# Frequency products between the block-Toeplitz products of a sequence convolution on TensorE

## The chip, the cores and the metric

The kernel runs on one core of a Trainium2 chip. The metric is the device time of one execution in microseconds (us), and the number of a version is the median of its runs. Engines are named as in the profile: PE (TensorE's matmuls), PEld (its weight loads), DVE (VectorE), ACT (ScalarE), POOL (GpSimd) and SP (the queue that issues DMAs).

## The reference

A small network of four blocks on `x` of 32 batches, 256 tokens and 32 channels, float32: attention, a spectral sequence layer, a triangle product, an RNN, a row scan, a mixture of experts, a row scan, an RNN. The change lies in the second, `_L0_ffn_ref`. It is cut here to what is computed:

```python
# u = layernorm(x) as (b, T, d), T = 256, d = 32; phi (L, 16); Mpp, Mpm (16, d, d)
U_plus = causal_conv(phi, u)                 # written as FFTs of length 2048
U_minus = causal_conv(phi, u * sgn) * sgn    # sgn = +1, -1, +1, ...
out = einsum('btkd,k,kde->bte', U_plus, sigma ** 0.25, Mpp)
out = out + einsum('btkd,k,kde->bte', U_minus, sigma ** 0.25, Mpm)
out = out + sum(einsum('btd,de->bte', shift(u, i), Mu[i]) for i in range(3))
...
# four such results, on the first T, T/2, T/4 and T/8 tokens, are added with weights
```

With the filters and the matrices multiplied out, each of the four parts is a causal convolution over time with a 32 x 32 matrix for every lag.

## The kernel before

All of it is one hand-written program in Bass: every engine has its own list of instructions and waits on semaphores, so the order on PE is the order in which the code is written. Most products are float32, and one `matmul` of the program appears in the trace as two passes, each a weight load (PEld) and a matmul (PE). The counts of the trace are of passes; those of an order list are of matmuls.

The convolution is split. Tokens of the first T/4 are convolved in the time domain: `segment(3, 0, 8)` and `segment(2, 8, 16)` are block-Toeplitz products, with four lags by 32 channels (128 rows) by 128 columns as weights and 256 down to 32 columns of `xn` streamed past them. Both add into PSUM bank 6 (`onto`, line 867). The array is used whole, 128 rows by 128 columns (the profile's 128*128). The later tokens go over frequencies: `frequencies(k0, rows, w)` is 128 products, one for each of 128 frequencies, of a 32-column weight tile (the data, `x_fb`) with 64 columns streamed (the filters). Four of them, one for each 32-column strip of the array, stand behind each other in the order (loop `k`), so that four results are made side by side. The first call reads 128 rows (128*32) and writes banks 0 to 3; the second reads 64 rows (64*32) and writes banks 4 to 7. In this text they are **A** and **B**.

PE's order around the change (lines 895 to 927):

```python
segment(3, 0, 8)                       # 8 matmuls, weights toep
(wait x_f_act, x_f_dve, spectra)
frequencies(0, slice(0, P), w_fr[0])   # A, then signals y_f_ps
segment(2, 8, 16)                      # 16 matmuls, signals stu_ps
(wait y_f 4)
way_back(y_f, ...) twice               # L891, 32-column tiles, 128 columns streamed
(wait stu_rows)
frequencies(4, slice(0, 2 * C), ...)   # B, signals y_f_ps
(wait x_stu) 16 matmuls of r_stu       # "the turn of the rows"
centre_tri(0), centre_tri(1)           # L280, 128 x 128, 512 columns
(wait y_f 8) way_back(y_f2, ...)       # L891, 64 columns streamed
```

Others wait as follows. DVE and ACT copy the spectra into `x_f` (lines 1682 and 1365) and signal `x_f_dve` and `x_f_act`. DVE turns the products of A, then those of B, with four transposes each (`turn_products`, line 1712, on `y_f_ps`). ACT copies bank 6 into `r_stu` on `stu_ps` (line 1388). DVE adds the first half of the results into `xQ` (line 1718).

Of the kernel before, what the change touches and what calls it, by code (L numbers as in the profile page):

```python
# [21 lines left out]
P = 128  # L22
B, H, W, C = 32, 16, 16, 32
T = H * W
NQ = P // C
# [31 lines left out]
FREQ = HT  # L57
# [50 lines left out]
def build(nc, force_steps=False, **d):  # L108
    x, out = d["x"], d["out"]
    with ExitStack() as ctx:  # L110
# [3 lines left out]
        def sem(name):  # L114
            return ctx.enter_context(nc.semaphore(name))
# [61 lines left out]
        toep = arena[:, AT_TOEP:AT_TOEP + N_TOEP].rearrange("p (t e) -> p t e", e=C)  # L177
# [17 lines left out]
        w_f, w_fr = [], []  # L195
# [33 lines left out]
        def S(name):  # L229
            if name not in s:  # L230
                s[name] = sem(name)
            return s[name]
# [11 lines left out]
        def flat(a, j):  # L244
            return a[:, j * BANK:(j + 1) * BANK]
# [17 lines left out]
        def ln_at(k):  # L263
            return CH * k - (3 if k > 2 else 0)
# [397 lines left out]
        def _(pe):  # L662
            mm = pe.matmul

            def full(ps, lhsT, rhs):
                return mm(ps, lhsT, rhs, start=True, stop=True)  # L666
# [195 lines left out]
            def lag(seg, m):  # L862
                return toep[:, SEG_AT[seg] + 4 * m:SEG_AT[seg] + 4 * m + 4, :]

            def onto(k, lo, hi, lhs, at, start=False, stop=False, **kw):

                return mm(bank[:, k, lo * B:hi * B], lhs, xn[:, at * B:(at + hi - lo) * B], start=start, stop=stop, **kw)  # L867

            def segment(seg, lo, hi):
                pe.wait_ge(S(f"toep{seg}_in"), 16 * NQ)  # L870
                for m in range(hi):
                    t0 = max(lo, m)
                    last = onto(6, t0, hi, lag(seg, m), t0 - m, start=(m == 0 and seg == 3), stop=(m == hi - 1),
                                skip_group_check=True)
                return last

            def frequencies(k0, rows, w):
                y_ps = bank[:, k0:k0 + 4, :].rearrange("p k n -> p (k n)")
                for n in range(FREQ // NQ):
                    for k in range(NQ):  # L880
                        f = FREQ // NQ * k + n
                        last = full(y_ps[C * k:C * k + C, 2 * C * n:2 * C * n + 2 * C], x_fb[rows, f, :],
                                    w[rows, f // FI, f % FI, :, :])
                last.then_inc(S("y_f_ps"), 1)

            def way_back(y, at, gs, k, ts):
                n = ts.stop - ts.start
# [5 lines left out]
                last.then_inc(S("back_f"), 1)  # L893

            pe.wait_ge(S("ln_applied"), ln_at(2) + 1)
            segment(3, 0, 8)


            pe.wait_ge(S("x_f_act"), 4)
            pe.wait_ge(S("x_f_dve"), 4)  # L900
            pe.wait_ge(S("spectra"), C)
            frequencies(0, slice(0, P), w_fr[0])
            segment(2, 8, 16).then_inc(S("stu_ps"), 1)

            pe.wait_ge(S("y_f"), 4)
            way_back(y_f, 0, range(0, 4), 0, slice(0, HT))
            way_back(y_f, 4, range(4, 8), 1, slice(0, HT))

            pe.wait_ge(S("stu_rows"), 1)
            frequencies(4, slice(0, 2 * C), w_fr[1])  # L910

            pe.wait_ge(S("x_stu"), 1)
            for r in range(NQ):
                for q in range(NQ):
                    last = full(bank[C * q:C * q + C, 0, r * P:(r + 1) * P], ident[:, C * r:C * r + C],
                                r_stu.rearrange("p (n b) -> p n b", b=B)[:, :, G * q:G * q + G])
# [31 lines left out]
            for m in range(16):  # L948
                last = full(bank[:, 4 + m // 4, (m % 4) * P:(m % 4 + 1) * P], xm[:, m * P:(m + 1) * P], wb)
# [3 lines left out]
            for j in range(CH):  # L953
                last = full(bank[:, j, :], wg, flat(xm, j))
# [8 lines left out]
            for m in range(64):  # L963
                at, part = m // 8, m % 8 // 2
                last = mm(bank[C * part:C * part + C, 4 + at // 4, (at % 4) * P:(at % 4 + 1) * P], b_s[:, m, :],  # L965
                          a_bd[:, m, :, :], start=(m % 2 == 0), stop=(m % 2 == 1))
# [3 lines left out]
            for m in range(8):  # L970
                pe.wait_ge(S("z_cols_sb"), m // 4 + 1)
                last = pe.transpose(bank[:, 4 + m // 4, (m % 4) * P:(m % 4 + 1) * P], z_cols[:, m * P:(m + 1) * P], ident)
# [5 lines left out]
            for m in range(8):  # L978
                pe.wait_ge(S("z_n"), m // 4 + 1)
                last = pe.transpose(bank[:, 6 + m // 4, (m % 4) * P:(m % 4 + 1) * P], zn[:, m * P:(m + 1) * P],  # L980
                                    ident)
# [6 lines left out]
            for jj in range(16):  # L988
                for q in range(NQ):
                    last = full(bank[C * q:C * q + C, jj // 4, (jj % 4) * P:(jj % 4 + 1) * P], wz[:, jj % 8, :],  # L990
                                zT[:, (2 * q + jj // 8) * P:(2 * q + jj // 8 + 1) * P])
# [1125 lines left out]
```

## Time and profile before

| | us |
|---|---|
| median of 3 runs (356.26 to 356.7) | 356.38 |
| the profiled execution | 356.39 |
| its span, first to last instruction | 354.6 |
| PE busy | 321.2 (91%) |
| PE weight loads busy | 220.6 (62%) |
| DVE busy | 213.9 (60%) |
| ACT busy | 191.2 (54%) |
| POOL busy | 72.9 (21%) |
| chain that ended last, PE's share | 68% |

The profile is of one execution. PE's busy time holds the latency of pipelined passes, so neighbouring passes overlap in it. The chain follows the last instruction back to what released it; "issue" in it is time in which the engine waited for nothing that the profile shows. The granted clock of TensorE is 1.00 at its upper level of 2.4 GHz and 0.50 at its lower one of 1.2 GHz.

### The profile page before, as it was taken

Reading aid. Unit: us, or ns where it says so; the run is one execution under the profiler, and the core shown is the slowest. Engines: PE = TensorE matmul, PEld = TensorE weight load, DVE = VectorE, ACT = ScalarE, POOL = GpSimd, SP = SyncE. Lnnn points to the kernel's source line nnn. Section 1 sums busy time; section 2 is a strip of 40 time slices with the busy share of each in tenths; the row PEclk is TensorE's granted clock in tenths of the full one; section 3 lists DMA queues with packets and bytes.
Section 4 is the critical chain, followed back from the end, with each engine's and each line's share of the span. In section 5 each row is a group of like instructions: output and inputs, shape, how many; then the busy total and the mean of one; then the engine's idle time right before and its main releaser. Section 6 shows DMA issues by size and latency. Waiting matters only on the chain.

```text
span 354.6 us, 9939 instructions
## 1 busy us (share of the span) xinstructions
PE 321.2 (91%) x4254; PEld 220.6 (62%) x4254; DVE 213.9 (60%) x458; ACT 191.2 (54%) x417; POOL 72.9 (21%) x79
## 2 busy tenths in 40 slices
PE   6978999999999899989887999979999989998990
PEld 2445665656655788956655537957756757763980
DVE  5689957879974732134876766343437353444993
ACT  2898779898868530014395355654345425323650
POOL 4027688877660000100000000000003000000100
PEclk9999999999999999969999999999999999999996
DMA  7970000000007000003000000000000000000004
GB/s 219 151 213 4 2 2 2 4 4 2 5 22 157 2 4 4 4 3 62 2 0 2 2 0 3 0 5 2 2 0 2 0 2 2 3 2 1 2 0 121
DMA packets 7572, 8.99 MB, mean 25 GB/s; under 512 B 3856, under 2 KB 6816, under 8 KB 7200
## 3 DMA queue, kind: packets, MB, share of 16 engines
q1 hardware_dynamic: 5862, 7.28, 9.5%
q10 hardware_dynamic: 1664, 1.05, 1.0%
q8 instruction: 35, 0.57, 0.7%
q14 instruction: 11, 0.09, 0.1%
HBM read 5.70 MB, written 1.05 MB: 19 GB/s over the span
## 4 chain that ended last, share of the span: by engine, by line
PE 68%; DVE 12%; ACT 9%; issue 4%; DMA 4%; SPq 2%; DVEq 0%; ACTq 0%
PE bank L666 28%; PE bank L1125 6%; PE bank L286 6%; PE bank L1039 4%; PE bank L1050 4%; PE bank L280 4%; DMA arena<-in_w_spec 4%; PE bank L867 2%; PE bank L891 2%; PE bank L303 2%; SPq L530 2%; PE bank L1016 1%; PE bank L780 1%; PE bank L768 1%; PE bank L965 1%
## 5 line engine op out<-in xcount | busy, mean ns | idle before, releaser
L343 ACT ACTIVATE sq<-bank 128x512 f32<-128x512 f32 x33 | 19.5, 591 | 41.1 <-PE bank L280 30.4
L349 ACT ACTIVATE lnv<-bank 128x512 f32<-128x512 f32 x33 | 19.7, 596 | 39.3 <-PE bank L286 39.2
L666 PE MATMUL bank<-xn,sb_w_attn 128*128 128x512 f32 x64 | 34.5, 621 | 3.2 <-DVE attn_scratch L1625 1.8
L286 PE MATMUL bank<-sq,sb_consts 128*128 128x512 f32 x66 | 34.2, 608 | 0.4 <-ACT sq L343 0.4
L590 POOL COPY arena<-arena 64x512 f32<-64x512 f32 (+1 forms) x32 | 33.0, 1105 | 5.4 <-ACT arena L1313 4.6
L1125 PEld LDWEIGHTS bank<-arena,sb_w_late 128*128 128x128 f32 x180 | 23.5, 191 | 10.2 <-DVE arena L1923 6.7
L666 PE MATMUL bank<-arena 64*32 64x256 f32 (+4 forms) x450 | 25.6, 389 | 2.2 <-ACT arena L1313 1.3
L582 POOL TENSOR_TENSOR attn_scratch<-attn_scratch 128x512 f32<-128x512 f32 x16 | 20.4, 1272 | 33.2 <-DVE attn_scratch L1635 33.2
L1050 PE MATMUL bank<-arena,sb_w_late 128*128 128x128 f32 x136 | 26.4, 277 | 0.0
L1039 PE MATMUL bank<-arena,sb_consts 128*128 128x128 f32 x136 | 26.1, 276 | 0.0
L1125 PE MATMUL bank<-arena,sb_w_late 128*128 128x128 f32 (+1 forms) x180 | 25.8, 280 | 0.2 <-DVE arena L334 0.2
L1455 ACT ACTIVATE arena<-bank 128x128 f32<-128x128 f32 x68 | 18.9, 277 | 12.6 <-PE bank L1050 12.5
L1923 DVE SCALAR_TENSOR_TENSOR arena<-bank,xn 128x128 f32<-128x128 f32 x30 | 8.8, 292 | 26.3 <-PE bank L1125 25.6
L666 PEld LDWEIGHTS bank<-arena 64*32 64x32 f32 (+3 forms) x450 | 16.3, 170 | 13.2 <-issue 6.1
L280 PE MATMUL bank<-xQ,sb_consts 128*128 128x512 f32 x36 | 20.4, 661 | 1.6 <-DMA sb_consts<-in_consts 1.4
L1039 PEld LDWEIGHTS bank<-arena,sb_consts 128*128 128x128 f32 x136 | 20.5, 192 | 1.4 <-issue 1.4
L354 ACT ACTIVATE rs<-lnv 128x512 f32<-128x512 f32 x33 | 20.8, 630 | 1.0
L1050 PEld LDWEIGHTS bank<-arena,sb_w_late 128*128 128x128 f32 x136 | 20.6, 192 | 0.2
L666 PE MATMUL bank<-sb_consts 128*128 128x512 f32 (+1 forms) x46 | 19.9, 546 | 0.0
L666 PE MATMUL bank<-arena,attn_scratch 128*32 128x128 f32 (+2 forms) x768 | 17.4, 246 | 2.7 <-issue 2.0
L666 PEld LDWEIGHTS bank<-wvo,xn 128*128 128x128 f32 x128 | 15.9, 191 | 6.1 <-issue 6.1
L666 PEld LDWEIGHTS bank<-arena,attn_scratch 128*32 128x32 f32 (+1 forms) x768 | 15.9, 135 | 4.4 <-issue 3.2
(220 smaller groups left out, 633.7 us busy)
## 6 DMA issues: line engine op xcount, KB each, us to landing
sb_w_late<-in_w_late SPq DMA_DIRECT2D x1, 1100.5 KB, 17.4
arena<-in_w_spec SPq DMA_DIRECT2D x4, 256.0 KB
arena<-arena SPq DMA_DIRECT2D x4, 256.0 KB, 4.2
arena<-fourier SPq DMA_DIRECT2D x1, 768.0 KB, 15.3
sb_w_attn<-in_w_attn SPq DMA_DIRECT2D x1, 641.0 KB, 7.6
xR<-in_x ACTq DMA_DIRECT2D x4, 128.0 KB, 3.2
xR<-in_x SPq DMA_DIRECT2D x4, 128.0 KB, 3.9
arena<-arena SPq DMA_DIRECT2D x4, 128.0 KB, 2.5
```

Of the source, the lines that this page charges most:

```text
L280: pe.matmul(bank[:, centre_bank(i), :], centre, src, start=True, stop=True).then_inc(S("ln_centred"), 1)
L286: pe.matmul(bank[:, var_bank(i), :], mean32, sq[:, i % 2, :], start=True, stop=True)\
L343: act.activation(sq[:, i % 2, :], bank[:, centre_bank(i), :], ACT.Square).then_inc(S("ln_squared"), 1)
L349: act.activation(lnv[:, i % 2, :], bank[:, var_bank(i), :], ACT.Ln, bias=LN_EPS[norm_of(i)])\
L354: act.activation(rs[:, i % 2, :], lnv[:, i % 2, :], ACT.Exp, scale=-0.5).then_inc(S("ln_rstd"), 1)
L582: link(pool.tensor_tensor(qn[:, u % QN, :], qe[:, u % 2, :], qn[:, u % QN, :], ALU.mult))
L590: pool.tensor_copy(w_f[w_][to, m::C // 2, :, :], turned[to, w_, m % TURNS, :, :].rearrange("p k (n i) -> p k n i", i=FI))\
L666: return mm(ps, lhsT, rhs, start=True, stop=True)
L1039: mm(place(s, h), ident, z_[:, h, s % RES, :, :], start=True, stop=False)
L1050: mm(place(s_, h), rvt[i], before(h, s_ % RES), start=False, stop=True)\
L1125: last = mm(bank[:, 4 + h % 2, B * lo:B * hi], band[i][:, w, :], carry[:, h - 1, w + lo:w + hi, :], start=(w == 1), stop=(w == 2), skip_gr ...
L1455: act.activation(y_[:, h, s_ % RES, 1:PASS + 1, :], bank[:, 4 + h + 2 * (s_ % 2), 0:PASS * HALF].rearrange("p (n g) -> p n g", g=HALF), AC ...
```

## The change

`segment` now issues one matmul and `frequencies` takes the values of `n` that it runs over (four matmuls for each). PE's order is written out anew: ahead of each of the segment 3 matmuls but the first stand four values of `n` of A (16 matmuls), and the last four values stand behind the last of them. The waits for `x_f_act`, `x_f_dve` and `spectra` stand behind the first matmul of segment 3. Between the 16 matmuls of segment 2 stands one value of `n` of B each (4 matmuls), sixteen in all; the other half of B (`n` from 16 on, banks 6 and 7) stays behind `stu_rows`. No matmul is added or taken away, and no other engine's list is changed.

```diff
-            def segment(seg, lo, hi):
-                pe.wait_ge(S(f"toep{seg}_in"), 16 * NQ)
-                for m in range(hi):
-                    t0 = max(lo, m)
-                    last = onto(6, t0, hi, lag(seg, m), t0 - m, start=(m == 0 and seg == 3), stop=(m == hi - 1),
-                                skip_group_check=True)
-                return last
-
-            def frequencies(k0, rows, w):
+            def segment(seg, lo, m, hi):
+                t0 = max(lo, m)
+                return onto(6, t0, hi, lag(seg, m), t0 - m, start=(m == 0 and seg == 3), stop=(m == hi - 1),
+                            skip_group_check=True)
+
+            def frequencies(k0, rows, w, ns):
                 y_ps = bank[:, k0:k0 + 4, :].rearrange("p k n -> p (k n)")
-                for n in range(FREQ // NQ):
+                for n in ns:
                     for k in range(NQ):
                         f = FREQ // NQ * k + n
                         last = full(y_ps[C * k:C * k + C, 2 * C * n:2 * C * n + 2 * C], x_fb[rows, f, :],
                                     w[rows, f // FI, f % FI, :, :])
-                last.then_inc(S("y_f_ps"), 1)
+                return last
...
             pe.wait_ge(S("ln_applied"), ln_at(2) + 1)
-            segment(3, 0, 8)
-
-
+            pe.wait_ge(S("toep3_in"), 16 * NQ)
+            segment(3, 0, 0, 8)
             pe.wait_ge(S("x_f_act"), 4)
             pe.wait_ge(S("x_f_dve"), 4)
             pe.wait_ge(S("spectra"), C)
-            frequencies(0, slice(0, P), w_fr[0])
-            segment(2, 8, 16).then_inc(S("stu_ps"), 1)
+            for m in range(1, 8):
+                frequencies(0, slice(0, P), w_fr[0], range(4 * m - 4, 4 * m))
+                segment(3, 0, m, 8)
+            frequencies(0, slice(0, P), w_fr[0], range(28, 32)).then_inc(S("y_f_ps"), 1)
+            pe.wait_ge(S("toep2_in"), 16 * NQ)
+            for m in range(15):
+                segment(2, 8, m, 16)
+                frequencies(4, slice(0, 2 * C), w_fr[1], range(m, m + 1))
+            segment(2, 8, 15, 16).then_inc(S("stu_ps"), 1)
+            frequencies(4, slice(0, 2 * C), w_fr[1], range(15, 16))
 
             pe.wait_ge(S("y_f"), 4)
             way_back(y_f, 0, range(0, 4), 0, slice(0, HT))
             way_back(y_f, 4, range(4, 8), 1, slice(0, HT))
 
             pe.wait_ge(S("stu_rows"), 1)
-            frequencies(4, slice(0, 2 * C), w_fr[1])
+            frequencies(4, slice(0, 2 * C), w_fr[1], range(16, 32)).then_inc(S("y_f_ps"), 1)
```

PE's order where segment 3 meets A, before. Line 867 is a segment's matmul, line 666 with `arena,attn_scratch` and 32x64 is a frequency product (32 columns of weights, 64 streamed):

```order
L867 MATMUL bank<-xn,arena 128x256
L867 MATMUL bank<-xn,arena 128x224
L867 MATMUL bank<-xn,arena 128x192
L867 MATMUL bank<-xn,arena 128x160
L867 MATMUL bank<-xn,arena 128x128
L867 MATMUL bank<-xn,arena 128x96
L867 MATMUL bank<-xn,arena 128x64
L867 MATMUL bank<-xn,arena 128x32
L666 MATMUL bank<-arena,attn_scratch 32x64 x128
L867 MATMUL bank<-xn,arena 128x256 x9
```

The same place with the change:

```order
L867 MATMUL bank<-xn,arena 128x256
L666 MATMUL bank<-arena,attn_scratch 32x64 x16
L867 MATMUL bank<-xn,arena 128x224
L666 MATMUL bank<-arena,attn_scratch 32x64 x16
L867 MATMUL bank<-xn,arena 128x192
```

The one run of 128 products has become eight pieces of 16, with a matmul of segment 3 ahead of each.

PE's order at the end of segment 2 and in B, as a piece of the difference:

```order
 L867 MATMUL bank<-xn,arena 128x64
+L666 MATMUL bank<-arena,attn_scratch 32x64 x4
 L867 MATMUL bank<-xn,arena 128x32
-L891 MATMUL bank<-arena,attn_scratch 32x128 x64
-L666 MATMUL bank<-arena,attn_scratch 32x64 x128
+L666 MATMUL bank<-arena,attn_scratch 32x64 x4
+L888 MATMUL bank<-arena,attn_scratch 32x128 x64
+L666 MATMUL bank<-arena,attn_scratch 32x64 x64
 L666 MATMUL bank<-attn_scratch,sb_consts 32x128 x16
```

Of B's 128 products 64 have moved ahead of the way back (line 891, now 888), four behind each of the 16 matmuls of segment 2, and 64 are left behind it.

## Rows read from the trace of the kernel before

**Rows 1.** The page: PE's busy time, and its granted clock in 40 slices.

```profile
PE 321.2 (91%) x4254; PEld 220.6 (62%) x4254; DVE 213.9 (60%) x458; ACT 191.2 (54%) x417; POOL 72.9 (21%) x79
...
PEclk9999999999999999969999999999999999999996
```

**Rows 2.** The chain: shares by engine; then start, us and what, 135 to 152.

```profile
PE 68%; DVE 12%; ACT 9%; issue 4%; DMA 4%; SPq 2%; DVEq 0%; ACTq 0%
```

```profile
135.90 0.80 issue
...
150.55 1.21 issue
```

**Rows 3.** Timeline, 129 to 159: start, us, engine, line, out<-in, count, [idle before].

```profile
129.29 2.49 PE L867 MATMUL bank<-xn,arena 128*128 128x256 f32 x16
129.43 0.69 DVE L1682 COPY attn_scratch<-bank 128x512 f32<-128x512 f32 x1 [0.76 <-PE bank L666]
...
131.70 4.20 PE L666 MATMUL bank<-arena,attn_scratch 128*32 128x64 f32 x250
...
136.97 5.94 PE L867 MATMUL bank<-xn,arena 128*128 128x256 f32 x32
...
142.84 3.76 PE L891 MATMUL bank<-arena,attn_scratch 128*32 128x128 f32 x128
...
146.53 4.01 PE L666 MATMUL bank<-arena,attn_scratch 64*32 64x64 f32 x218
148.30 2.11 PEld L666 LDWEIGHTS bank<-arena,attn_scratch 64*32 64x32 f32 x128 [0.20 <-issue]
151.76 1.29 PE L666 MATMUL bank<-arena,attn_scratch 64*32 64x64 f32 x38 [1.21 <-issue]
...
152.97 1.93 PE L666 MATMUL bank<-attn_scratch,sb_consts 128*32 128x128 f32 x32
153.10 2.51 DVE L1712 STREAM_TRANSPOSE attn_scratch<-bank 128x512 f32<-128x512 f32 x4 [5.74 <-PE bank L666]
154.84 3.54 PE L280 MATMUL bank<-xQ,sb_consts 128*128 128x512 f32 x4
...
158.31 3.12 PE L891 MATMUL bank<-arena,attn_scratch 128*32 128x64 f32 x128
```

**Rows 4.** Windows: busy of each engine (instructions), PEclk, DMA share, GB/s.

```profile
149.00:151.00 2.00, 1.55 (x99) 1.41 (x91) 0.00 (x0) 0.00 (x0) 0.00 (x0) 1.00 0.03 8
151.00:153.00 2.00, 1.24 (x42) 1.07 (x41) 0.00 (x0) 0.00 (x0) 0.00 (x0) 0.55 0.04 8
153.00:155.00 2.00, 2.00 (x35) 1.52 (x33) 1.90 (x4) 0.00 (x0) 0.00 (x0) 0.50 0.00 0
...
157.00:159.00 2.00, 2.00 (x33) 0.74 (x35) 0.00 (x0) 1.13 (x2) 0.00 (x0) 0.75 0.01 4
```

**Rows 5.** Timeline of PE, 125 to 129.3: whole-array passes between tiled ones.

```profile
124.60 1.13 PE L286 MATMUL bank<-sq,sb_consts 128*128 128x512 f32 x2
125.66 3.70 PE L666 MATMUL bank<-arena,attn_scratch 128*32 128x128 f32 x128
129.29 0.48 PE L867 MATMUL bank<-xn,arena 128*128 128x256 f32 x1
```

**Rows 6.** Timeline of PE, 177.6 to 181.2: whole-array passes in a row.

```profile
177.68 3.60 PE L666 MATMUL bank<-arena,sb_w_late 128*128 128x512 f32 x8
181.11 0.59 PE L666 MATMUL bank<-sb_consts 128*128 128x512 f32 x1
```

**Rows 7.** Timeline of PE, 240.5 to 241.7: tiled passes between whole-array ones.

```profile
240.59 1.08 PE L303 MATMUL bank<-xR,sb_consts 128*32 128x128 f32 x32
241.60 0.38 PE L1125 MATMUL bank<-arena,sb_w_late 128*128 128x128 f32 x1
```

**Rows 8.** DMA queues: the page's; then in 133 to 137.5 alone.

```profile
q8 instruction: 35, 0.57, 0.7%
```

```profile
q8 instruction: 1, 0.02, 1.4%
```

## The prediction

> **What bounds the kernel now.** I read the page first: PE is busy for 91% of the span [rows 1], and the chain that ended last is 68% PE [rows 2]. That mean says nothing yet of this stage, so I read the chain and the timeline from 129 to 161 us. There the chain is PE's own row of work: segment 3 from 129.29, A from 131.70, segment 2 from 136.97, the way back from 142.84, B from 146.53, the turn of the rows from 152.97, two centring products from 154.84, the second way back from 158.31 [rows 3]. No wait on another engine ends late in it: DVE's transposes of B's products start at 153.10 and take 2.51 us, so they end at 155.6, long before 158.31. A microsecond more or less of PE work here moves the end of the kernel by a microsecond.
>
> In that row PE loses time in two ways. First, it stands still with "issue" as the only cause, 0.80 us in A and 1.21 us in B [rows 2], and briefly ahead of 148.30 [rows 3]. Second, the granted clock is 1.00 up to 151, 0.55 in the two microseconds from 151, 0.50 from 153 and 0.75 from 157 [rows 4]: the lower level for some 6.8 us. What PE did before it fell was B, 64 rows by 32 columns at a time with the two stops in it. The page's slice of clock 6 in the middle of the program is this place [rows 1].
>
> **The change, part by part.** It moves PE instructions only. The work is the same; what counts is the order.
>
> *Changes of shape, added.* Before, PE goes from whole-array passes to tiled ones and back once around A, and once more to the way back. Afterwards it does so 22 times more: 7 around A's pieces and 15 around B's. What one such round trip costs can be read. Whole-array side: eight passes of 512 columns in a row take 181.11 - 177.68 = 3.43 us, 0.43 each [rows 6]; two such passes between tiled ones take 125.66 - 124.60 = 1.06 us, where 0.86 would be the pace [rows 5]. So 0.20 us is paid for the first weight load, which nothing hides, and for the array running empty. Tiled side: 128 tiled passes between others take 129.29 - 125.66 = 3.63 us [rows 5], 32 of the same form take 241.60 - 240.59 = 1.01 us [rows 7]; the 96 more cost 2.62 us, so 0.109 for four, and the 32 should take 0.87. The other 0.14 us is the change of shape. Together 0.34 us.
>  - B's 15 round trips: 15 x 0.34 = 5.1 us.
>  - A's 7: segment 3 is narrow, and its own loads already show there: 16 passes take 131.70 - 129.29 = 2.41 us [rows 3], where their 2304 columns at 0.43 us for 512 are 1.93. That is 0.06 for each of 8 matmuls which is not paid again, so 0.30 each is nearer (0.34 less most of that): 7 x 0.30 = 2.1 us.
>  - Together 7.2 us. Both ends: nothing hidden and a dearer change with 64-row tiles, up to 0.40 x 22 = 8.8; only the tiled side paid, 0.14 x 22 = 3.1.
>
> *Wait moved forward.* The waits for the spectra now stand behind one segment matmul, whose two passes end about 0.63 us after 129.29, at 129.92. DVE's last copy of a spectrum ends at 129.43 + 0.69 = 130.12 [rows 3]. PE, with all of A and both segments queued behind the wait, stands for some **0.25 us** that segment 3 covered before.
>
> *Stops, removed.* One pass is two instructions, and A and B are the places where PE runs through them fastest: 250 passes of A in 4.20 us less the 0.23 of the last one's own length [rows 3], 0.016 us a pass. In the 4.5 us around A's stop the DMA engines moved one packet, an instruction block (0.57 MB in 35 such packets on the page, 16 KB each) [rows 8]. I read the stops as PE waiting for its next block of instructions. Between segment matmuls instructions are used up more slowly: a piece of A with its segment matmul is 34 passes in some 1.2 us (0.035 a pass, twice as slow), one of B 10 passes in some 0.9 us (five times), so the stops of A and of B's first half should go: 0.80 and 1.21 in the chain, to which the gaps between the passes' starts add some 0.3, 2.3 us in all. B's second half still runs in one piece behind the way back; I leave 0.2 us of stop there: **-2.1 us**. The bounds are 0 and -2.3. The Trainium skill, "Runtime: NRT & Kernel Launch", Instruction fetch mechanics, has it that blocks of 16 KB are fetched one after the other ahead of use and that crossing into the next is mostly hidden. The trace has 0.80 and 1.21 us that are not hidden; by the page these stops would be something else, this term would be 0 and the sum 361.7.
>
> *Clock.* If B never runs 6 us long, I expect the clock to stay at 1.00. Then B's last 38 passes, which took 152.97 - 151.76 = 1.21 us [rows 3], take 38 x 0.016 = 0.6 us and the same 0.2 of change of shape behind them: -0.4. The two centring products, 158.31 - 154.84 = 3.47 us for four passes of 512 columns, take 4 x 0.43 = 1.72 [rows 3, 6]: **-1.75 us**. The turn of the rows and the second way back gain nothing: the one is as slow as other strided passes at full clock, the other ran at the upper level already. With the clock as it is now the term is 0.
>
> *Costed at nothing.* `stu_ps` comes later by the interleaved half of B, but ACT's copy of bank 6 (0.6 us) lies under the way back of 3.7 us. A's transposes on DVE (2.5 us) lie under segment 2, now longer. B's transposes, 2.51 us after B's end, lie under the turn of the rows (1.87) and the centring products; with those at 1.72 us the cover is 3.6 us, 1.1 us to spare. B's first half needs banks 4 and 5, whose readers are done by the waits ahead of A. SP and POOL have nothing moved.
>
> Sum: 7.2 + 0.25 - 2.1 - 0.4 - 1.75 = +3.2 us. The profiled execution took 356.39 us (span 354.6, 1.8 around it), and the median is 356.38: **359.6 us**.
>
> **The rivals.**
>
> *The clock falls all the same.* The way back, B's second half and its neighbours still follow narrow work: the last matmuls of segment 2 stream 96, 64 and 32 columns, each between changes of shape, so PE's array is empty for much of that time. For it: the fall at 151 came in this very stretch. Against: in B before, half of the rows were unused for 6 us without a break, now for 2.2 us. It takes back the 2.15 us, 361.7 us, and up to a microsecond more where the way back falls into it. It decides from a fall anywhere between 145 and 160 us.
>
> *Instruction supply does not improve.* If the stops come with A's and B's tiles rather than with the rate of instructions, or move to B's second half and the turn of the rows, the -2.1 goes: 361.7 us. For it: B's second half has the same pace. Against: no stop in the way back, with the same tile form and half the rate.
>
> *Faster: weight loads are pulled ahead across a change of shape.* Segment matmuls and frequency products use different operands and there are always more of both queued. If the loads of the next piece run while the last one streams, the 0.20 of the whole-array side goes, 22 x 0.14 = 3.1 us are left, and the sum is 3.1 + 0.25 - 2.1 - 0.4 - 1.75 = -0.9: 355.5 us. It decides from a round trip under (2.1 + 0.4 + 1.75 - 0.25) / 22 = 0.18 us. Against: both [rows 5] and [rows 7] have free queues ahead of the change and pay it fully. The Trainium skill, "TensorE: Matmul & The Clock Gate", Step-by-step, says that PE's window of 64 instructions pulls a weight load ahead of matmuls in flight where row groups don't conflict or the load goes to the background buffer. In the trace the 1.06 us of [rows 5] shows no such gain across a change of shape.
>
> *No change.* A round trip of about 0.18 us gives 356.4 us.
>
> That the change doesn't do what it says can be left out: the order shows every piece where it was meant.
>
> **How the numbers follow.** A measurement of this kernel can tell about 0.2% (0.7 us) from no change. The forecast of 359.6 us has a chance of 0.60 (358.8 to 361.2 for a round trip at 0.29 to 0.40); the clock falling all the same 0.17 at 361.7; supply unchanged 0.11 at 361.7; faster 0.08 at 355.5; no change 0.04. The likeliest gives the time. The range reaches down to 358.0, for a round trip at about 0.26, and up to 362.2, over the two rivals at 361.7; it leaves out the cases under it, 0.12, and a few hundredths above. Faster 0.08, within 0.2% 0.04, slower 0.88.
>
> **What would show it.** Right: from segment 3's start to the turn of the rows PE takes 28.6 us or so instead of 23.7; every whole-array pair of 256 columns between pieces lasts about 0.63 us to the next tiled pass, where the pace is 0.43; no "issue" of a microsecond in A; granted clock 1.00 from 145 to 160 and the centring products at 1.7 us; A's first piece waiting for DVE's copy of line 1682. Wrong: pairs at their old pace of 0.43 us (then faster), a clock of 0.50 in that stretch, or "issue" idle of over a microsecond left.

## The result and the profile after

The changed kernel takes 359.15 us in the median of four runs (358.3 to 361.27); the kernel before takes 356.32 us beside it (354.23 to 356.7). The ratio is 1.0117, with a 95% interval of 1.0065 to 1.0169: slower by 2.8 us, clear of the 0.7 us that can be told from no change. The forecast was 359.6. Executions more than 1.5% above the fastest of the same kernel are left out of every ratio and every count of executions below. The profiled execution of the changed kernel took 358.3 us (span 356.5), 1.9 us more than that of before, and is the fastest of its four.

The timeline of the changed kernel from 129 to 164 us, in the columns of [rows 3]: PE's rows, and DVE's last copy of a spectrum (line 888 was 891 before, 1686 was 1682):

```profile
129.07 0.70 PE L867 MATMUL bank<-xn,arena 128*128 128x256 f32 x2
129.21 0.69 DVE L1686 COPY attn_scratch<-bank 128x512 f32<-128x512 f32 x1 [0.76 <-PE bank L666]
...
130.00 0.73 PE L666 MATMUL bank<-arena,attn_scratch 128*32 128x64 f32 x32 [0.23 <-issue]
...
131.24 0.73 PE L666 MATMUL bank<-arena,attn_scratch 128*32 128x64 f32 x32
...
138.38 0.70 PE L867 MATMUL bank<-xn,arena 128*128 128x256 f32 x2
...
139.29 0.70 PE L867 MATMUL bank<-xn,arena 128*128 128x256 f32 x2
...
151.62 3.77 PE L888 MATMUL bank<-arena,attn_scratch 128*32 128x128 f32 x128
...
155.32 2.22 PE L666 MATMUL bank<-arena,attn_scratch 64*32 64x64 f32 x128
...
157.47 1.08 PE L666 MATMUL bank<-attn_scratch,sb_consts 128*32 128x128 f32 x32
...
158.48 1.98 PE L280 MATMUL bank<-xQ,sb_consts 128*128 128x512 f32 x4
...
160.40 3.05 PE L888 MATMUL bank<-arena,attn_scratch 128*32 128x64 f32 x128
...
163.38 1.13 PE L286 MATMUL bank<-sq,sb_consts 128*128 128x512 f32 x2
```

From start to start, against [rows 3] (the end of the second way back before was at 161.36 us, where line 286 starts):

| stretch | before | after | difference |
|---|---|---|---|
| segment 3 and A | 7.68 | 9.31 | +1.63 |
| segment 2 (after: with half of B) | 5.87 | 13.24 | +7.37 |
| way back | 3.69 | 3.70 | 0.0 |
| B (after: its second half) | 6.44 | 2.15 | -4.29 |
| turn of the rows | 1.87 | 1.01 | -0.86 |
| centring products | 3.47 | 1.92 | -1.55 |
| second way back | 3.05 | 2.98 | -0.07 |

They add up to 2.2 us; the stretch began 0.2 us earlier, and the spans differ by 1.9. Two steps of the chain of the changed kernel, one piece of B and the matmul of segment 2 beside it:

```profile
139.08 0.28 PE bank L666 x8
139.36 0.63 PE bank L867 x2
139.99 0.28 PE bank L666 x8
```

A whole-array pair of 256 columns with one piece of B lasts 0.91 us. Without a change of shape the pair would be 0.43 and the eight passes 0.12: 0.36 us for the round trip. The profile shows no idle time in it. PE is "busy" throughout, and its busy time has risen by 4.6 us to 325.8:

```profile
PE 325.8 (91%) x4254; PEld 220.2 (62%) x4254; DVE 213.8 (60%) x458; ACT 191.3 (54%) x417; POOL 72.9 (20%) x79
...
PEclk9999999999999999999999999999999999999996
```

The page's clock has no 6 in the middle any more: the granted clock is 1.00 until the kernel's end. So, between these two profiles, the change cost round trips (from whole-array passes to tiled ones and back) and gave back stops and clock.

### The profile page after: what moved, and what is told of

Read it like the earlier page. It is cut to its first block, busy times and chain, and to the rows that moved or that the text cites. A ratio compares the mean times of both kernels' runs of the same rounds, so it can differ in the third digit from the quotient of the medians.

```text
span 356.5 us, 9939 instructions
## 1 busy us (share of the span) xinstructions
PE 325.8 (91%) x4254; PEld 220.2 (62%) x4254; DVE 213.8 (60%) x458; ACT 191.3 (54%) x417; POOL 72.9 (20%) x79
## 4 chain that ended last, share of the span: by engine, by line
PE 68%; DVE 12%; ACT 9%; DMA 4%; issue 4%; SPq 2%; DVEq 0%; ACTq 0%
PE bank L666 28%; PE bank L1129 6%; PE bank L286 6%; PE bank L1043 4%; PE bank L1054 4%; DMA arena<-in_w_spec 4%; PE bank L280 4%; PE bank L867 3%; PE bank L888 2%; PE bank L303 2%; SPq L530 2%; PE bank L1020 1%; PE bank L780 1%; PE bank L768 1%; PE bank L969 1%
## 5 line engine op out<-in xcount | busy, mean ns | idle before, releaser
L666 PE MATMUL bank<-arena,attn_scratch 128*32 128x128 f32 (+2 forms) x768 | 21.3, 247 | 0.9 <-DVE attn_scratch L1681 0.6
L666 PEld LDWEIGHTS bank<-arena,attn_scratch 128*32 128x32 f32 (+1 forms) x768 | 17.2, 134 | 7.5 <-issue 5.9
L280 PE MATMUL bank<-xQ,sb_consts 128*128 128x512 f32 x36 | 18.8, 614 | 1.1 <-DVE xQ L1602 0.7
```

The costliest lines, as they stand in the source:

```text
L280: pe.matmul(bank[:, centre_bank(i), :], centre, src, start=True, stop=True).then_inc(S("ln_centred"), 1)
```

## The experiments

Three questions: is it the number of changes of shape that costs; what are the stops; and whose is the clock? The kernels ran on three chips. Ratios are against the kernel before on the same chip.

**A alone in pieces, B alone in pieces.** The diffs against the changed kernel:

```diff
 # A alone
-            for m in range(15):
-                segment(2, 8, m, 16)
-                frequencies(4, slice(0, 2 * C), w_fr[1], range(m, m + 1))
+            for m in range(16):
+                last = segment(2, 8, m, 16)
+            last.then_inc(S("stu_ps"), 1)
...
+            frequencies(4, slice(0, 2 * C), w_fr[1], range(32)).then_inc(S("y_f_ps"), 1)
 # B alone
-            for m in range(1, 8):
-                frequencies(0, slice(0, P), w_fr[0], range(4 * m - 4, 4 * m))
-                segment(3, 0, m, 8)
+            for m in range(8):
+                last = segment(3, 0, m, 8)
+            frequencies(0, slice(0, P), w_fr[0], range(32)).then_inc(S("y_f_ps"), 1)
```

> A alone is cut into pieces between the segment 3 matmuls; segment 2 and B run whole, as before. Theory (each added round trip between whole-array and tiled passes costs 0.3 us, and cutting a run only spares its stop for instructions): +2.1 us for 7 round trips, +0.25 for the wait on the last spectrum, -0.96 for A's stop; B keeps its two stops and the fall of the clock, so 357.7 us against 356.3, and the stretch from segment 3's first pass to segment 2's first takes 9.3 us instead of 7.7. Rival 1 (the time is lost in B alone, with its 64 rows): A's stretch gets shorter by the stop, under 355.5 us. Rival 2 (the clock is the main thing): no change in A's stretch but for the stop.

Measured: 356.81 us, ratio 1.0029 (0.9991 to 1.0066). Its timeline (it enters the stretch 1.7 us later than before did, as its clock also fell once near 30 us):

```profile
130.96 0.70 PE L867 MATMUL bank<-xn,arena 128*128 128x256 f32 x2
131.89 0.73 PE L666 MATMUL bank<-arena,attn_scratch 128*32 128x64 f32 x32 [0.23 <-issue]
...
140.21 5.94 PE L867 MATMUL bank<-xn,arena 128*128 128x256 f32 x32
...
154.51 0.85 PE L666 MATMUL bank<-arena,attn_scratch 64*32 64x64 f32 x38 [1.04 <-issue]
```

The stretch of segment 3 and A takes 140.21 - 130.96 = 9.25 us, as the theory had it (9.3), and both rivals fall. The whole is 0.3% over before where 0.4% was expected, inside its interval. B's stop is still there (1.04), and the clock fell again behind B: 0.50 from 157 to 159.

> B's first half alone is cut into 16 pieces behind the segment 2 matmuls; segment 3 and A run whole. Theory: +5.1 us for 15 round trips, -1.6 for B's two stops, -2.8 for the clock (B's tail 0.4, the turn of the rows 0.86, the centring products 1.55), A's stop of about 1 us stays: +0.7, 357.0 us. Rival (cutting is what keeps instructions and clock in hand, also for A): A's stop vanishes too or the time lies under 356.

Measured: 361.13 us in the median of six runs, two of them far off; the other four lie between 357.01 and 361.68, and the ratio, 1.0142 (1.0086 to 1.0198), rests on them. The profiled execution is the fastest, 357.01 us as expected, with A's stop of 0.80 us still in it and its segment 2 with B's half at the pace of the changed kernel. The ratio says that as a rule it is worse than that execution, and I can't tell from the profile why, so the expected time is not confirmed. A's stop does not vanish with B's cutting; the rival falls.

**Fewer, larger pieces.**

```diff
-            for m in range(15):
-                segment(2, 8, m, 16)
-                frequencies(4, slice(0, 2 * C), w_fr[1], range(m, m + 1))
-            segment(2, 8, 15, 16).then_inc(S("stu_ps"), 1)
-            frequencies(4, slice(0, 2 * C), w_fr[1], range(15, 16))
+            for m in range(16):
+                last = segment(2, 8, m, 16)
+                if m == 15:
+                    last.then_inc(S("stu_ps"), 1)
+                if m % 4 == 3:
+                    frequencies(4, slice(0, 2 * C), w_fr[1], range(m - 3, m + 1))
```

> As the changed kernel, but B's first half stands in 4 pieces of four values of n, behind every fourth matmul of segment 2, not in 16. Same work, 12 round trips fewer. Theory (cost by the number of changes of shape): 12 x 0.33 = 4.0 us less than the changed kernel, so about 355.1 us where that one is at 359.1, and segment 2 with B's first half takes some 8.9 us instead of 12.9. Rival (cost by the amount of B's work that stands among segment matmuls): the same 359 us.

Measured: 354.66 us, ratio 0.9997 (0.9963 to 1.003). The changed kernel, on another chip, had 1.0112 (below), so this one stands 1.15% or 4.1 us lower. Its timeline:

```profile
139.24 1.99 PE L867 MATMUL bank<-xn,arena 128*128 128x256 f32 x8
141.16 0.73 PE L666 MATMUL bank<-arena,attn_scratch 64*32 64x64 f32 x32
...
148.31 3.76 PE L888 MATMUL bank<-arena,attn_scratch 128*32 128x128 f32 x128
```

Segment 2 with the same half of B takes 148.31 - 139.24 = 9.07 us instead of 13.24: 4.17 for 12 round trips, 0.35 each. The cost goes by the number of round trips, not by the work between them.

**The same order without a change of shape.** Segment 3 as strips of 32 columns, the shape of A:

```diff
             def segment(seg, lo, m, hi):
                 t0 = max(lo, m)
+                if seg == 3:
+                    for k in range(NQ):
+                        last = mm(bank[C * k:C * k + C, 6, t0 * B:hi * B], toep[:, SEG_AT[3] + 4 * m + k, :],
+                                  xn[:, 0:(hi - t0) * B], start=(m == 0), stop=(m == hi - 1), skip_group_check=True)
+                    return last
```

> As the changed kernel, but each matmul of segment 3 is four matmuls of 32 columns of weights side by side, the tiled shape of A's pieces; the result is the same, with 96 weight loads and passes more. So A's round trips are no change of shape any more, while the order stays. Theory (it is the change of shape that costs): the stretch from segment 3's first pass to segment 2's first falls from 9.3 us by up to 7 x 0.3 to about 7.2, or to some 8.6 if PE is then held by its supply of instructions (64 x 2 more of them). Rival (a change of operands costs, whatever the shape): 9.3 us as in the changed kernel or more. Time about 357.5 against 359.1.

Measured: 358.14 us, ratio 1.0099 (1.006 to 1.0139), beside the changed kernel once more:

> The changed kernel once more, beside the others on this chip. Expected as before: 359 us, stretch from segment 3 to the turn of the rows 28.4 us, clock 1.00 in it; if the clock's fall depends on where the execution stands, another profile can show it at 0.50 there and be 2 us longer.

This one measured 358.53 us, ratio 1.0112 (1.0072 to 1.0151), with the clock at 1.00 in this stretch of its profile too. The timeline of the strips:

```profile
129.60 0.61 PE L873 MATMUL bank<-xn,arena 128*32 128x256 f32 x8
130.64 0.73 PE L666 MATMUL bank<-arena,attn_scratch 128*32 128x64 f32 x32 [0.43 <-issue]
131.16 0.59 PE L873 MATMUL bank<-xn,arena 128*32 128x224 f32 x8
131.53 0.71 PE L666 MATMUL bank<-arena,attn_scratch 128*32 128x64 f32 x32
...
134.25 0.54 PE L666 MATMUL bank<-arena,attn_scratch 128*32 128x64 f32 x20 [0.74 <-issue]
...
137.71 0.41 PE L666 MATMUL bank<-arena,attn_scratch 128*32 128x64 f32 x12 [1.11 <-issue]
...
138.70 0.70 PE L867 MATMUL bank<-xn,arena 128*128 128x256 f32 x2
```

A piece of A with the 224-column matmul takes 131.53 - 130.64 = 0.89 us; in the changed kernel the same pair took 131.24 - 130.00 = 1.24. The order is the same, the operands change as often, and the 0.35 us is gone: it was the change of shape (the whole array's first weight load, which nothing hides, goes with it and is not priced apart). But stops of 0.74 and 1.11 us came in its place, with 4 times the instructions for segment 3, and the stretch to segment 2 takes 9.10 us instead of 9.31. The theory's figure with such stops (8.6) was too low. As a whole the kernel can't be told from the changed one (1.0099 against 1.0112): the timeline shows the price of the shape, the time does not.

**B moved, not cut up.**

```diff
-            for m in range(15):
-                segment(2, 8, m, 16)
-                frequencies(4, slice(0, 2 * C), w_fr[1], range(m, m + 1))
-            segment(2, 8, 15, 16).then_inc(S("stu_ps"), 1)
-            frequencies(4, slice(0, 2 * C), w_fr[1], range(15, 16))
+            for m in range(16):
+                last = segment(2, 8, m, 16)
+            last.then_inc(S("stu_ps"), 1)
+            frequencies(4, slice(0, 2 * C), w_fr[1], range(16))
```

(Segment 3 and A whole, as before.)

> B's first half is moved, whole, between segment 2 and the way back; nothing is cut further. Theory: no round trip more (one more change between tiled shapes, about 0.15 us), A's stop stays, B's halves of 2 us each stand between slower users of instructions, so both of B's stops go (-1.6) and the clock stays at 1.00 (-2.8): 352.1 us. Rival (the stops go only with interleaving): stops of over 1 us stay in B's first half, and the clock falls: about 356.4 us.

Measured: 352.65 us, ratio 0.9928 (0.9892 to 0.9963). The stops in its chain:

```profile
135.69 1.09 issue
...
150.47 0.33 issue
```

B's stop has shrunk to 0.33 us without any interleaving, and the clock is at 1.00; the rival falls. One profile with the clock at 1.00 says little by itself, as the further profiles of the kernel before show.

**Moved once more, between the parts of the way back; and A in halves.** In the second, six matmuls of segment 2 stand between A's halves:

```diff
 # b_halves
             way_back(y_f, 0, range(0, 4), 0, slice(0, HT))
+            frequencies(4, slice(0, 2 * C), w_fr[1], range(16))
             way_back(y_f, 4, range(4, 8), 1, slice(0, HT))
 # few, in addition
+            frequencies(0, slice(0, P), w_fr[0], range(16))
+            for m in range(6):
+                last = segment(2, 8, m, 16)
+            frequencies(0, slice(0, P), w_fr[0], range(16, 32)).then_inc(S("y_f_ps"), 1)
+            for m in range(6, 16):
+                last = segment(2, 8, m, 16)
```

> B's first half stands between the two parts of the way back, its second half behind them; segment 3, A and segment 2 as before. Theory: B's stops partly go and the clock stays as in the kernel that moves the half behind segment 2 (0.993 of the time before), with one more change between tiled shapes (0.15 us): 352.8 us; A's stop of 1 us stays. Rival (only the place behind segment 2, where a block of instructions is in store, spares the stop): a stop of 1 us more, 353.8 us.

Measured: 353.91 us, ratio 0.9989 (0.9952 to 1.0025); stops of 0.81, 0.29 and 0.51 us, so the rival's figure was the nearer one. From before it can't be told.

> Two halves of A with six matmuls of segment 2 between them, B's first half between the two parts of the way back, its second half behind them: one round trip more than before (0.35 us) instead of 22, and no run of A or B over 2.1 us. Theory: the stops (2.3 us) go, the clock stays (-2.8), each change between tiled shapes costs 0.15 (two more): 356.3 - 2.3 - 2.8 + 0.35 + 0.3 = 351.8, under the 352.6 of the kernel that only moved B's half if its stop of 1.1 us in A goes. Rival (a stop comes anyway, once in so many instructions): a stop of 1 us stays somewhere, 352.8 or more.

Measured: 352.14 us, ratio 0.9929 (0.9893 to 0.9965). Its chain, and the rows of its timeline with these stops:

```profile
147.04 0.49 issue
...
150.50 0.75 issue
```

```profile
147.52 1.33 PE L888 MATMUL bank<-arena,attn_scratch 128*32 128x128 f32 x38 [0.49 <-issue]
148.79 1.72 PE L666 MATMUL bank<-arena,attn_scratch 64*32 64x64 f32 x90
151.25 0.84 PE L666 MATMUL bank<-arena,attn_scratch 64*32 64x64 f32 x38 [0.75 <-issue]
```

A's stop is gone, and 1.24 us of stops stand further down. The kernel is no faster than the one that moved B alone. The rival is right that a stop comes anyway: the stops are not a property of long runs that cutting them removes. Against the halves of B alone, A's 0.81 us went and 0.44 came back in the later stops (0.80 there, 1.24 here).

**More instructions on purpose.** The kernel with B moved, both segments in strips (the loop over `k` above for either segment).

> As the kernel that only moves B's first half behind segment 2 (352.6 us), but both segments are issued as 32-column strips, four matmuls for each one: 72 matmuls, 288 PE instructions more, the same columns streamed, and no change of shape between segments and A any more. Theory (PE gets one block of 256 instructions every 3.4 us at best): three changes less save 0.6 us at most, but more than one further block has to come in this stretch, so stops grow by 1 to 3 us: 353 to 355 us, with the stop of 1.1 us in A no smaller. Rival (the stops belong to the runs of A and B, not to the number of instructions): the stops stay as they were and the time falls to 352.0 us or less.

Measured: 352.23 us, ratio 0.9921 (0.9897 to 0.9946). Its chain:

```profile
134.61 1.34 issue
...
147.03 0.13 issue
...
150.30 0.32 issue
```

Stops of 1.79 us instead of 1.42: they grew with the instructions, but by 0.4 us, not by 1 to 3, and the saved changes of shape made up for it. Neither side's figure of time is borne out beyond the interval: the rival's 352.0 is nearer, its "stops as they were" is not. 192 of the 288 are segment 2's, where PE is slow for each instruction, so most of them had time to arrive.

**An unused whole-array matmul in the middle of B**, order of before; it computes nothing that is read:

```diff
-            frequencies(4, slice(0, 2 * C), w_fr[1], range(32)).then_inc(S("y_f_ps"), 1)
+            frequencies(4, slice(0, 2 * C), w_fr[1], range(16))
+            keep_busy(1, 2)
+            frequencies(4, slice(0, 2 * C), w_fr[1], range(16, 32)).then_inc(S("y_f_ps"), 1)
```

> Order of before, but one unused whole-array matmul of 512 columns stands in the middle of B (two passes, 0.86 us and 0.34 for the round trip). It tells whether B's 6 us without a break are behind the stop and the clock. Theory: +1.2 for the filler, B's second stop (1.4) mostly hidden behind it, the clock stays at 1.00 from 151 to 158 (-2.8): about 353.5 us. Rival (the clock falls for what comes later, the turn of the rows): clock 0.50 again near 153 to 158 and 356.3 us or more.

Measured: 353.34 us, ratio 0.9972 (0.9938 to 1.0006), with 0.04 us of stop in B and the clock at 1.00. Its timeline:

```profile
146.81 2.31 PE L666 MATMUL bank<-arena,attn_scratch 64*32 64x64 f32 x128
149.05 1.13 PE L666 MATMUL bank<-sb_consts 128*128 128x512 f32 x2
150.11 2.48 PE L666 MATMUL bank<-arena,attn_scratch 64*32 64x64 f32 x128
152.52 1.08 PE L666 MATMUL bank<-attn_scratch,sb_consts 128*32 128x128 f32 x32
```

B with the filler takes 152.52 - 146.81 = 5.71 us. B without it, at full clock, takes 5.70 (below): the extra work is paid by the stop that it covers.

**The kernel before, profiled twice more.** Its times on these chips ran from 352 to 358 us, and the 2.8 us that I had given to the clock hung on one profile.

> The kernel before, unchanged, for a second profile of it. Its times on this chip run from 351.9 to 357.4 us and go with the mean granted clock (0.981 to 0.984 near 357, 0.991 near 353). Theory (the fall of the clock in B, the turn of the rows and the centring products is a matter of the execution, and worth 2.8 to 3.4 us): a profile with mean clock 0.99 has 1.00 from 145 to 160, the turn of the rows at 1.08 us instead of 1.93, the centring products at 1.98 instead of 3.54, the same two stops, and takes 353 us. Rival (it always falls here, and the spread of times comes from elsewhere): 0.50 near 151 to 158 again.

> The same once more: a profile with mean clock 0.983 has the fall near 151 to 158 and 356.5 us, one with 0.99 has none and 353 us; anything in between has a fall of one half of that length.

The first took 352.83 us at a mean clock of 0.992, the second 356.81 at 0.982. Windows of the first, in the columns of [rows 4]:

```profile
149.00:151.00 2.00, 1.47 (x92) 1.33 (x85) 0.00 (x0) 0.00 (x0) 0.00 (x0) 1.00 0.03 8
151.00:153.00 2.00, 1.33 (x58) 1.26 (x61) 0.44 (x1) 0.00 (x0) 0.00 (x0) 1.00 0.03 8
```

and of the second:

```profile
151.00:153.00 2.00, 1.00 (x38) 1.00 (x37) 0.00 (x0) 0.00 (x0) 0.00 (x0) 0.59 0.00 0
153.00:155.00 2.00, 2.00 (x42) 1.43 (x34) 1.66 (x3) 0.00 (x0) 0.00 (x0) 0.50 0.03 8
```

The timeline of the first has the turn of the rows and the centring products at full clock, behind a stop in B at the place where the other has one of 1.50:

```profile
146.74 3.72 PE L666 MATMUL bank<-arena,attn_scratch 64*32 64x64 f32 x218
151.67 0.83 PE L666 MATMUL bank<-arena,attn_scratch 64*32 64x64 f32 x38 [1.21 <-issue]
152.44 1.08 PE L666 MATMUL bank<-attn_scratch,sb_consts 128*32 128x128 f32 x32
153.45 1.98 PE L280 MATMUL bank<-xQ,sb_consts 128*128 128x512 f32 x4
```

The same program, with its stops in the same places, has executions in which the clock falls after B and others in which it does not. These two are 4.0 us apart, 0.3 of it from the longer stop.

## Why the prediction was right, and where it was not

**Round trips: right, a little small.** Priced at 0.34 us from [rows 5 to 7], 0.30 for the narrow ones, 7.2 us in all. Segment 2 with B's half took 13.24 us, where its own 5.87 and 128 passes at 0.0156 (2.0) make 7.9: 5.4 us for 15, 0.36 each (5.1 forecast). Segment 3 and A took 9.31, where 2.41, A's 256 passes (4.0) and 0.3 for the one round trip of before make 6.7; less the wait, 2.35 us for 7 (2.1 forecast). Together 7.7. The strips show that it is the shape, the four pieces that it is the number. The rival of weight loads pulled ahead is gone: pairs last 0.63 us, as forecast, and not 0.43. The Trainium skill, "TensorEngine Tiling (Array Packing)", Key Properties, states that changing the tiling mode, unlike changing the tile, drains TensorE; the 1.24 and 0.89 us of the same pair with and without a change of shape agree.

**Wait moved forward: right.** Forecast 0.25 us for DVE's copy; 0.23 in the timeline, ahead of 130.00, as that copy ends at 129.90.

**Stops: the reading as instruction supply holds, the size was too small, and cutting is not what removes them.** Forecast -2.1, with 0 and -2.3 as bounds. No idle time over 0.25 us is left in the stretch. From segment 3's start to B's end (the first four rows of the table) it grew by 28.40 - 23.68 = 4.72 us, so 7.7 + 0.25 - 4.72 = 3.2 us went. B's tail at the lower clock is 0.4 of that, as forecast; the stops are 2.8, beyond the bound.

Where the stops stand tells what they are. In [rows 3] A's comes with 6 of A's passes left and B's with 38 of B's passes left: 6 + 32 + 128 + 218 = 384 passes apart, or 3 x 128. In the kernel with A in halves 90 + 38 = 128 passes lie between its two. In all fourteen traces 21 "issue" stops of over 0.1 us stand in this stretch, apart from the wait for the last spectrum. Counted from the program's start, every one comes after a multiple of 256 loads and matmuls plus the same 125, whatever work stands there. The traces also have the packets of q8, the instruction queue of [rows 8], 16 KB each. Every one of the 21 stops ends 1.3 to 1.6 us after such a packet has landed; in B before, the packet began at 149.34 and took 0.88, and PE went on at 151.76. In this stretch no packet begins sooner than 3.3 us after the one before it, while PE runs through 128 short passes in 2.0 us. So PE stands still where its next 256 instructions are not there yet. The changed kernel reaches B's point at 156.97, 1.9 us after the packet landed, and does not stop.

So anything that takes PE's time between two such points covers a stop: 7.7 us of changes of shape in the changed kernel, a slower piece of work next to B (its half moved, its stop down to 0.33), the filler. Cutting by itself does not. The Trainium skill, "Runtime: NRT & Kernel Launch", Instruction fetch mechanics, states that blocks hold 16 KB, 256 instructions, and that crossing from one to the next is mostly hidden. The traces agree on the 256 and differ on the second: 0.8 to 1.5 us show twice in every profile of before.

**The turn of the rows: wrong.** "The turn of the rows and the second way back gain nothing: the one is as slow as other strided passes at full clock." It fell from 1.87 to 1.01 us. I had compared it with line 323's passes, which are strided differently; the row of the same passes at full clock was not to be had before. It was the clock: the further profiles of before have it at 1.93 us with the fall and at 1.08 without.

**Centring products: right but for a term.** -1.55 instead of -1.75: I left out their own change of shape, 0.2 us.

**The clock stays: right for the profile, more often true in the runs, but credited in full against a fall that before does not always have.** The mean clock of each execution is on record. In the profiles a mean of 0.982 or 0.983 goes with a fall behind B, and 0.990 or more with none. Before has 0.989 or more in 18 of 68 executions on the three chips, the kernel with A alone in pieces (B whole) in 3 of 11, the three with sixteen small pieces of B in 13 of 23 (the changed kernel itself in 6 of 10), and the six kernels with B in a few parts (four pieces, moved, in halves, with the filler) in 61 of 66. The filler, which changes nothing but B, has it in 11 of 12. So breaking B up does make the upper level more frequent, as forecast. It is no certainty: a mean doesn't tell where in the kernel a fall lies, and what decides in a single execution is open. The step that carried no margin is that B, whole, brings the fall. In the execution of 352.83 us B ran whole for 5.7 us and the clock stayed up.

**The sum: close, in part by luck.** Between the two first profiles the forecast was +3.2 us, and the stretch grew by 2.2 (the spans by 1.9): against the forecast, round trips added 0.5 and the centring products 0.2, and the stops took off 0.7 more and the turn of the rows 0.9 more. The medians, which mix executions with and without the fall, are 2.8 apart, and that this is so near to 3.2 is luck. With the clock up on both sides my terms make 7.2 + 0.25 - 2.1 = 5.35; on the chip where both ran, four executions of each at a mean clock of 0.990 or more have medians of 358.4 and 352.3 us, 6.1 apart.

**Nothing else moved.** DVE's second transposes ended at 160.1, 0.3 us before the second way back began: the cover that I gave 1.1 us of slack was nearly used up, since the turn of the rows had become shorter.

## What to carry to other kernels

Count the changes between whole-array and tiled passes on PE before putting one kind between the other: here each round trip cost 0.35 us, as much as 22 tiled passes, and none of it shows as idle time. When PE stops in a run of short passes and waits for nothing that the profile shows, count the instructions between such stops and compare them with the packets of the instruction queue; such a stop is better covered by moving a whole slow piece of work next to it than by cutting the run. And where one profile shows a fall of the clock, take a second profile of the same kernel before crediting its end to a change: moving half of B gave 0.9928 of the time before, 2.6 us. With the clock up on both sides (a mean of 0.989 or more, same chip) the medians are 352.4 and 353.7 us, so about half of it came, by this estimate, from having fewer executions in which the clock falls.

## What the runs showed that I had not expected

The turn of the rows, 32 passes of 128 strided columns, takes 1.08 us at the upper clock and 1.93 at the lower: strided reading did not bound it, though line 323's passes of the same size take 2.01 at the upper clock. The stops keep their places by the count of instructions and not by the work: they grew from 1.42 to 1.79 us with 288 instructions more, and moved down the program when A was halved.

The same kernel before ran at 352.83 and at 356.81 us, with mean granted clocks of 0.992 and 0.982, the fall there in one and absent in the other.
